# Idle products on TensorE at the ends of five kinds of stage in a four-layer gated decoder block

**Profiler page.** How to read it: one execution, slowest core, us unless ns; L and a number is a source line. 1 busy time by engine, 2 the same in 40 slices (tenths; PEclk the granted TensorE clock), 3 DMA queues, 4 the chain that set the end, 5 groups by cost and what they waited for, 6 DMA issues and landing times. The chain is left out here.

```text
span 2040.9 us, 29974 instructions
## 1 busy us (share of the span) xinstructions
PE 1864.5 (91%) x11160; PEld 1369.3 (67%) x11160; DVE 1125.2 (55%) x1924; ACT 753.5 (37%) x1539; POOL 912.0 (45%) x880
## 2 busy tenths in 40 slices
PE   4999998899779999979898888799998999999898
PEld 3777775888667777744556556677775666667676
DVE  2443432699438888857688584733333433343733
ACT  2444332688424444334304114423332323332522
POOL 0001561577206777533353342445552544453554
PEclk9998998999779999989899999899998999999999
DMA  7890411000011121100000000343433212211210
GB/s 315 336 379 27 148 34 43 1 0 0 7 29 42 63 67 34 34 19 1 35 0 2 0 1 16 129 150 133 151 134 107 87 67 89 92 61 63 92 54 19
DMA packets 49964, 156.24 MB, mean 77 GB/s; under 512 B 4423, under 2 KB 27060, under 8 KB 49188
## 3 DMA queue, kind: packets, MB, share of 16 engines
q1 hardware_dynamic: 49828, 154.44, 20.6%
HBM read 153.10 MB, written 1.32 MB: 76 GB/s over the span
## 5 line engine op out<-in xcount | busy, mean ns | idle before, releaser
L2046 POOL TENSOR_TENSOR f_sg<-f_sg,f_gate 128x448 f32<-128x448 f32 x209 | 244.6, 1170 | 180.9 <-ACT f_sg L2017 180.9
L2141 DVE TENSOR_TENSOR f_h<-f_sg,f_U 128x448 f32<-128x448 f32 x209 | 129.9, 621 | 276.7 <-POOL f_sg L2046 276.7
L2017 ACT ACTIVATE f_sg<-f_G 128x448 f32<-128x448 f32 x256 | 139.9, 547 | 332.1 <-PE f_G L1922 331.0
L2878 POOL TENSOR_SCALAR x_v<-x_v 125x512 f32<-125x512 f32 x96 | 139.9, 1486 | 143.8 <-DVE x_v L3025 143.8
L1920 PE MATMUL f_G<-f_xh,f_wh 128*128 128x448 f32 x256 | 171.5, 670 | 9.1 <-DVE f_wl L2062 7.7
L2268 ACT ACTIVATE f_sg<-f_zc,f1w_vec 128x448 f32<-128x448 f32 x128 | 86.0, 672 | 140.7 <-DVE f_zc L2283 140.3
L3025 DVE TENSOR_TENSOR x_v<-x_kv,x_bvb 125x512 f32<-125x512 f32 x96 | 66.4, 692 | 110.9 <-PE x_kv L2915 110.9
L2994 ACT ACTIVATE x_kT<-x_kv,pack 128x500 f32<-128x500 f32 x96 | 65.1, 678 | 159.9 <-PE x_kv L2904 158.2
L1961 PE MATMUL f_Y<-f_h,f2h_raw 128*128 128x448 f32 x256 | 117.1, 545 | 2.6 <-DVE f_h L2141 2.6
L2235 PE MATMUL f_Y<-f_h,f1w_raw 128*128 128x448 f32 x256 | 117.3, 541 | 0.1
L2283 DVE TENSOR_SCALAR f_zc<-f_G,f_low,f_high 128x448 f32<-128x448 f32 x128 | 94.7, 740 | 37.3 <-PE f_G L2190 35.7
(11 more groups left out here) (412 smaller groups left out, 4421.4 us busy)
## 6 DMA issues: line engine op xcount, KB each, us to landing
f_gate<-gates SPq DMA_DIRECT2D x56, 896.0 KB, 4.5
x_ctxT<-in_ctxT_dram SPq DMA_DIRECT2D x32, 1500.0 KB, 12.3
x_ctx<-in_ctx_rows_dram SPq DMA_DIRECT2D x16, 1536.0 KB, 10.1
f1w_raw<-in_L_ffn_W_dram SPq DMA_DIRECT2D x16, 256.0 KB, 3.0
f2h_raw<-in_L_ffn_W_up_dram SPq DMA_DIRECT2D x64, 64.0 KB, 3.6
f0w_raw<-in_L_ffn_W_dram SPq DMA_DIRECT2D x24, 128.0 KB, 2.3
f3w_WT<-in_f_weights_dram SPq DMA_DIRECT2D x2, 1536.0 KB, 8.1
x1f_cT<-in_cT_x1f_dram SPq DMA_DIRECT2D x1, 2048.0 KB, 8.4
```

What stands on the lines that cost most here:

```text
L2017: nc.scalar.activation(sg[:, n % SB, :], G[n % 2][:, 0:TB], ACT.Silu).then_inc(s["silu_done"], 1)
L2046: nc.gpsimd.tensor_tensor(part, part, gate[:, e % GB, block(b)], ALU.mult).then_inc(s["gated"], 1)
L2141: V.tensor_tensor(h[:, n % HB, :], value, factor, ALU.mult).then_inc(s["h_ready"], 1)
L2878: nc.gpsimd.tensor_scalar(vm, vm, 0.0, None, ALU.max).then_inc(s["vals_ready"], 1)
```

**Old kernel.**

| | before |
|---|---|
| time, median of 3 | 2041.76 us (2036.59 to 2048.95) |
| profiled execution, time | 2042.71 us |
| its span | 2040.9 us |
| TensorE products busy | 1864.5 us (91%) |
| VectorE / ScalarE / GpSimd busy | 1125.2 / 753.5 / 912.0 us |
| granted TensorE clock, mean | 0.949 of full speed |

**Task.**

```python
x -> for each layer i:
         x = x + tanh(g_xattn[i]) * cross_attention_i(layernorm(x), ctx)
         x = x + tanh(g_ffn[i])   * experts_i(layernorm(x))

def _layernorm(x, axis=-1, eps=1e-05):
    m = jnp.mean(x, axis=axis, keepdims=True)
    v = jnp.var(x, axis=axis, keepdims=True)
    return (x - m) / jnp.sqrt(v + eps)
```

**Modification.** At the end of TensorE's stream, idle products are added: ten of 128 columns in every norm, three of 128 columns and one of 448 in the first cross attention (around its last projection), two of 448 in the output product (`project_out`) and at the end of the last cross attention, and two or three of 448 at the end of the expert stages. They wait for nothing, they write PSUM banks that nobody reads any more (or a bank of their own), and they stand ahead of the barrier.

```diff
@@ normalise
+        idle = centred[0] if centre else ph.ps("idle", [P, BANK])
...
                     last.then_inc(inv_full, 1)
+                keep_clock(nc, g, idle, 10, P)
@@ cross_attention_0
                 turn_output(PAIRS - 1)
+                keep_clock(nc, g, score[:, 0, :], 3, P)
                 project(PAIRS - 1)
+                keep_clock(nc, g, score[:, 0, :], 1, TB)
@@ project_out
+        idle = ph.ps("idle", [P, BANK])
...
                     last.then_inc(full, 1)
+                keep_clock(nc, g, idle, 2, TB)
@@ routed_experts (layers 0, 2, 3)
                     down(n)
+                keep_clock(nc, g, G[0], 2, TB)
@@ experts of layer 1
                         down(n - LEAD)
+                keep_clock(nc, g, G[0], 3, TB)
@@ cross_attention_3
                         turn_output(j)
+                        keep_clock(nc, g, kv[0], 2, TB)
```

**Effect.** New time over old: 1.0042, so close to no change.

| | before | after |
|---|---|---|
| time, median of 22 runs each | 2039.22 us | 2048.41 us |
| ratio to before, 95% interval | | 1.0042 [1.0031, 1.0053] |
| span of the profiled execution | 2040.9 us | 2049.1 us |
| TensorE products busy | 1864.5 us | 1888.2 us |
| granted TensorE clock, mean | 0.949 | 0.958 |

The kernel is 9.2 us slower, within half a per cent, and more than the noise. TensorE is granted its higher clock for more of the time, and yet the kernel takes longer.

The account below looks back on a forecast made before the run. At stage ends nothing overlaps: TensorE waits for the barrier, then sometimes starts at the lower clock. Norm cost 22 us, less 10 us behind norms and 5 us elsewhere, gave 7 us slower: 2047 us, range 2024 to 2066.

Parts of the forecast that it names:

- the products are free only as long as VectorE's tail: At stage ends, idle products cost nothing while VectorE still works; in the last norm it ended 0.62 us after TensorE.
- The cost of the norms, put at 22 us: Ten norms' barriers come about 2.0 us later, up to 3.8 at the low clock: about 22 us in all.
- The little taken off for norms whose ends wait for loads: At norm ends that wait for loads anyway, the added cost is a little less; no size given.
- the stages behind the norms get back 10 us: Behind the norms, perhaps half the stages start at the higher clock, 1.5 to 2.5 us each, some 10 us.
- slow starts: First products of stages after idle times of 2.56 and 2.12 us start at the lower clock, costing 1.4 to 1.7 us.
- the other places are nearly free and bring about 5 us: Expert, first cross attention and output ends: longer VectorE tails; five or so places return 7 us, less 1 to 2.
- the 1 to 2 us put down for it: Deduction at the last cross attention's end, whose gap was 1.25 us and whose following norm was fast already.
- the sum: Over the whole kernel, 22 - 10 - 5, or 7 us slower: 2047 us, within 0.5%.
- The strongest way to the other side: Behind norms, products keep the clock up through whole openings: ten places return 3.5 us each, giving 2024 us; faster 0.25.

**Why the time rose: ten barriers held, and nothing new won behind them.**

The main cause is the ten idle products of 128 columns at the end of each of the ten norms. With them alone taken out of the changed kernel it takes 2035.9 us, ratio 0.9970 to the kernel before, where the whole change has 1.0042: they cost some 15 us. The traces show the same amount at one spot: the all-engine barrier that ends each norm. From the end of the last instruction of the other engines to the barrier, the ten norms together had 6.99 us before and 21.78 us after, 14.8 us more.

**That the products are free only as long as VectorE's tail: right.** VectorE ended 0.6 us behind TensorE at a norm's end, and ten products took 2.40 us. With three in place of ten, 0.83 us long, the held time fell to 7.40 us and the ratio to 0.9967.

**The cost of the norms, put at 22 us: too high, measured 14.8 us.** The prediction took ten products as 2.7 us, up to 4.5 us where the clock is low, from three that had taken 0.91 us or 1.63 us, and barriers as 2.0 us later, up to 3.8 us. The barriers were 1.6 us later: ten products took 2.40 us, and the first of them starts 0.16 us before the result of the product ahead of it is out. And the low clock never came: in all ten norms the products took 2.40 us, 275 ns a record; TensorE had by then been working without a pause for 4 us or more in each. The second row is of the idle products in the middle of the norms, where 32 of the 42 records are at the lower clock:

```profile
L104 PE MATMUL n_centred<-mean_w,ones x140: 275/275/275, 32.5 to 1896.4; 128*128 128x128 f32 x140
L104 PE MATMUL n_inv<-mean_w,ones x42: 275/421/561, 26.1 to 1889.5; 128*128 128x128 f32 x42
```

(durations of one record in ns, least, median and most). Held longer were then nine norms by 1.5 to 1.6 us, and by 0.6 us the one where ScalarE works on behind VectorE; a tail of another engine hides products as well as one of VectorE. The little taken off for norms whose ends wait for loads were not there: no norm was spared by a load.

**That the stages behind the norms get back 10 us: wrong.** The ten stages right behind the norms took 1366.61 us before, 1365.76 us with all but the norms' products, and 1367.67 us with the whole change. Even without the experts of layer 2, told of below, the other nine are 2.5 us shorter than before and 1.3 us shorter than without the norms' products, and not 10 us. Some openings did become fast, such as that of layer 1's cross attention (four products of 448 columns in 3.27 us instead of 4.96 us), but that one took 3.27 us also without the norms' products, after the same idle time of 2.12 us of TensorE as before. The prediction read slow starts as those after 2.1 us of idle time or more, and idle products as what fills such a gap; this start became fast with its gap unfilled. Over the first 10 us behind each of the ten norms the granted clock was on average 0.83 before, 0.86 with the whole change, and 0.86 with the norms' products taken out: the norms' products added nothing to what the other idle products bring.

The first 10 us behind the last norm, with the whole change and then without the norms' products (busy time and instructions of PE, PEld, DVE, ACT, POOL, then the granted clock):

```profile
1897.30:1907.30 10.00, 9.92 (x46) 9.26 (x46) 7.39 (x43) 7.24 (x13) 0.29 (x1) 0.66 0.00 0
```

```profile
1881.20:1891.20 10.00, 9.87 (x44) 9.13 (x45) 7.10 (x42) 6.92 (x12) 0.00 (x0) 0.66 0.01 2
```

The clock is 0.66 in both, that is, at 1.2 GHz for about two thirds of it, although ten products at 2.4 GHz had ended 0.75 us before the stage's first product. So the ten did not carry the clock through the router's 14 narrow products (8 columns each) that open this stage; these took 4.70 us with the change. In the kernel before, with nothing added, they had taken 3.26 us, and the clock over the same 10 us was 0.83:

```profile
1889.90:1899.90 10.00, 9.94 (x52) 8.70 (x53) 8.64 (x44) 8.62 (x16) 1.29 (x1) 0.83 0.01 2
```

With three idle products instead of ten the clock was 1.00 there in its one profiled execution, and the whole kernel was no faster for it than with none. One opening in one profile is therefore no measure of what idle products do.

The Trainium skill, on the page "TensorE: Matmul & The Clock Gate", section "What's actually happening", says that the clock follows how busy TensorE has been of late, and that the moment at which it changes varies from run to run. The executions of the changed kernel agree with the second part: over 22 of them the mean granted clock lay between 0.953 and 0.961, and the time between 2044.70 and 2055.76 us.

**That the other places are nearly free and bring about 5 us: right.** The kernel with all added products but the norms' is 6 us faster than before (0.9970, interval 0.9958 to 0.9983). Behind the first experts the norm's four products went from 4.65 us to 3.25 us, and the output stage from 7.13 us to 6.31 us. The end of the last cross attention does cost something: the barrier came 1.88 us behind the last of the other engines instead of 0.77 us, 1.1 us more, near the 1 to 2 us put down for it. The ends of the experts of layers 0 and 3 cost 0.2 us each (held 1.36 instead of 1.16 us, and 1.38 instead of 1.18 us).

**Why the sum came out right nevertheless: partly luck.** It was 22 - 10 - 5 = 7 us; the result is 9.2 us. The total of 2047 us came out near the measured 2048.41 us also because it started from 2041.76 us, the median of three runs, where 22 runs give 2039.22 us. In place of the 7 us stands some 15 us for the norms' products, net of the little that they bring, less 6 us for the others. The cost was put 7 us too high and the return 10 us too high, and the two misses nearly cancelled. The rise also holds the 3.6 us of layer 2's experts told of below, which stood in no term of the sum; without them it would be some 5.6 us, an estimate.

**The strongest way to the other side**, ten stages behind the norms that give back 3.5 us each, did not come: they gave back nothing together. A second experiment shows why one could believe in it. With the same lateness made by a VectorE instruction of 1.59 us, and TensorE idle meanwhile, the kernel took 2061.9 us, ratio 1.0096, 11 us slower than with the products, and the clock over the first 10 us behind the norms was 0.74 on average instead of 0.86. The products are worth 11 us against idling that long, and minus 15 us against not being late at all.

**Not explained:** some 3.5 us of the profiled span lie in the expert loop of layer 2, whose step was 1.993 us with the change and 1.960 us in the kernel before, at a clock of 1.00 in both, for 106 steps. With the norms' products taken out of the whole change it was 1.960 us too, and with these products alone 1.993 us. Taking the ten products out of the norm ahead of it left 1.993 us, and moving them to that norm's start gave 1.960 us, so neither their presence there nor the number of instructions ahead decides it. By the traces, the 15.8 us between the span with and without the norms' products are 14.6 us in the norms, 3.2 us in this stage, and 2.0 us less in the rest. The slower step does not carry the verdict: the held barriers alone are 14.8 us.

**Also open** is why the two kinds of product do not add up: with the norms' products alone the kernel took 2050.3 us, ratio 1.0038, 8 us over the kernel before and not 15, mostly by norms whose bodies came out 6.2 us shorter in its one profile.

**What to carry to other kernels.**

Idle products at the end of a stage are free up to the moment at which the slowest other engine ends; measure that tail (0.6 us here) and the length of the products (0.24 us each of 128 columns here) in the trace, and stay below it. Every microsecond past it is paid in full at each barrier, while what the clock gives back is a start of the next stage that may have been fast already, or that other idle products win back as well (3.27 us instead of 4.96 us at layer 1's cross attention, with either kind alone). A gain in mean clock (0.949 to 0.958 here) is no gain in time: count what was bought where.

**What the runs showed of the hardware.**

At the end of the last norm, TensorE's first product of the next stage came 0.75 to 0.76 us behind the last engine to end, whether that was VectorE (before, and with the delay) or TensorE with products that nobody reads.

An idle gap of TensorE 1.5 us longer at nine of ten norm ends (2.9 us instead of 1.4 us at the last one) cost 26 us by the medians (22.9 us by the profiled spans), where the delay itself was 1.6 us each. In the profiles the clock over the first 10 us behind the norms fell from 0.86 to 0.74 on average, and the stages right behind them were 6.6 us longer.

A loop at full clock, in which the trace shows TensorE busy all the time, ran at one of two paces 1.7% apart (1.960 and 1.993 us) and held it for over 200 us, between kernels whose loop is the same code. Differences of some 3 us in a stage like this one should not be given to a change on one profile.
